# Keys and values projected in one plain fp32 product instead of three with high and low parts, with the work around it put in another order

### Which function is being tuned?

```python
# x: (8, 256, 512); every batch has a context length kv_len and a table of 257 pages of 16 rows
q, k, v = x @ Wq.T, x @ Wk.T, x @ Wv.T          # 8 query heads, 4 key and value heads, 64 wide
q, k = rope(rms(q) * (1 + q_scale), pos), rope(rms(k) * (1 + k_scale), pos)
k_blocks[page, :, off], v_blocks[page, :, off] = k, v     # rows are written through the page table
attn = softmax(scores over the last 256 positions) @ v_all
attn = attn @ Wo.T
# 4-bit weights: (w_q - 7.5) * scale, in blocks of 64, plus a low-rank part
y1 = relu(attn @ w_up.T + b_up + attn @ up_a @ up_b)
out = x + y1 @ w_down.T + b_down + y1 @ down_a @ down_b
```

### What was edited?

Tokens and weights of keys and values stay in fp32 (four token tiles now have a buffer each), and `project_rows` issues one product per quarter of the depth. ScalarE's high copies and VectorE's low parts of both are gone; ScalarE only copies the transposed tokens out. Second, the order on the engines differs: the second query tile's projection and copy, the sines and the table load come earlier, fewer filler products stand ahead of the queries and more behind them, and VectorE finishes the first two key tiles and the queries' low part ahead of the third tile's rotation. Third, the last quarter of the fourth tile's projection comes behind the first pair of scores, and its copy and sums of squares come behind the first and second exponential.

```diff
-KL_TILES = KQ * (G // 2)
+KL_TILES = KQ - 1 + G // 2
...
# GpSimd
             key_factor(1, 3)
+            mask_of(0)
             key_factor(2, 4)
-            mask_of(0)
...
# ScalarE
-            for k in range(KD - 1):
-                kv_weights_high(k)
...
-            token_high(0)
-            kv_weights_high(KD - 1)
             queries_out(0)
-            query_sums(0, range(H // 2))
-            token_high(1)
-            query_sums(0, range(H // 2, H))
-            raw_rows(0)
-            token_high(2)
+            query_sums(0, range(H // 4))
+            tokens_out(0)
+            queries_out(1)
+            query_sums(0, range(H // 4, H))
             act.wait_ge(angles, 1)
...
+            tokens_out(1)
             nc.scalar.activation(warm[:, 1:2], half_pi[:], ACT.Exp)
+            raw_rows(0)
             key_sums(0)
+            tokens_out(2)
             raw_rows(1)
-            token_high(3)
             key_sums(1)
+            tokens_out(3)
...
+            positions_before()
             raw_rows(2)
             key_sums(2)
-            positions_before()
             query_high(0)
-            queries_out(1)
             for t in range(KQ):
                 key_high(t)
-            raw_rows(3)
-            key_sums(3)
...
                 if i < HEADS:
                     exp(i)
+                if i == LAST_KEYS - 3:
+                    raw_rows(KT - 1)
+                if i == LAST_KEYS - 2:
+                    key_sums(KT - 1)
...
# VectorE: weights_low(0 to 3) and token_low(0 to 3) are gone from among the angles
-            token_low(2)
             cosines(1)
             key_cosines(0)
             cosines(0)
             query_product(qm1, "C", cos_ready, qm1_ready)
             rotate_keys(0)
             query_product(qm2, "S", sin_ready, qm2_ready)
+            scale_keys(0)
+            rotate_queries()
+            keep_old_keys(0)
             key_cosines(1)
-            rotate_queries()
-            token_low(3)
-            scale_keys(0)
             rotate_keys(1)
-            keep_old_keys(0)
+            scale_keys(1)
+            keep_old_keys(1)
+            query_low(0)
+            turn_scales(0)
             key_cosines(2)
             key_sines(2)
-            scale_keys(1)
+            key_low(0, slice(0, G // 2))
             rotate_keys(2)
-            keep_old_keys(1)
+            key_low(1, slice(0, G // 2))
             scale_keys(2)
-            query_low(0)
-            turn_scales(0)
             for m in range(G // 2):
-                for t in range(KQ):
-                    key_low(t, slice(m, m + 1))
+                key_low(KQ - 1, slice(m, m + 1))
...
# TensorE
-            keep_busy(kv_bank[0], 9)
+            keep_busy(kv_bank[0], 2)
...
-                    mm = products(kv_bank[t][:], hi_lo([x[t % 2][:, k, :] for x in xgT], [w[:, k, :] for w in wkvs]), k == 0, k == KD - 1)
+                    mm = nc.tensor.matmul(kv_bank[t][:], xgT[t][:, k, :], wkv_raw[:, k, :], start=(k == 0), stop=(k == KD - 1))
...
-            for k in range(KD - 1):
+            for k in range(KD):
                 project_queries(0, range(k, k + 1))
                 project_queries(1, range(k, k + 1))
-            project_queries(0, range(KD - 1, KD))
-            keep_busy(kv_bank[0], 2)
+            keep_busy(kv_bank[0], 4)
             transpose_tokens(0)
-            project_queries(1, range(KD - 1, KD))
+            keep_busy(kv_bank[0], 3)
             project_rows(0, range(2))
...
             transpose_queries(0)
-            project_rows(3, range(2))
+            project_rows(3, range(1))
             transpose_keys(0)
+            project_rows(3, range(1, 2))
+            transpose_keys(1)
             project_rows(3, range(2, 3))
-            transpose_keys(1)
-            pe.wait_ge(k_sums, G * 2)
-            pe.wait_ge(row_out, 2)
             transpose_keys(2)
-            project_rows(3, range(3, KD))
-            keep_busy(pt_bank[1], 2)
...
                 if pair == 0:
-                    keep_busy(pt_bank[1], 7)
+                    project_rows(3, range(3, KD))
+                    keep_busy(pt_bank[1], 3)
```

More of the change, by code:

```diff
@@ L156, in build @@
         xT_raw, wq_raw = sp_("xT_raw", [P, KD, T]), sp_("wq_raw", [P, KD, D])
[L157 to L161, removed]
+        wkv_raw = sp_("wkv_raw", [P, KD, ROW])
         xg = sp_("xg", [P, KT, D])
@@ L165, in build @@
         e.close()
-        xgT = [[sp_(f"xgT{p}{i}", [P, KD, P], F32R) for i in range(2)] for p in "HL"]
+        xgT = [sp_(f"xgT{i}", [P, KD, P]) for i in range(KT)]
         old = sp_("old", [P, TT, ROW])
@@ L217, in build @@
         angles, trig_ready, qk_scales, cos_ready, sin_ready = [sem(n) for n in ("angles", "trig_ready", "qk_scales", "cos_ready", "sin_ready")]
[L218 to L221, removed]
+        q_ready, kv_ready, xgT_ready, xgT_out = [sem(n) for n in ("q_ready", "kv_ready", "xgT_ready", "xgT_out")]
+        q_out, q_sums, q_rstd, qm1_ready, qm1_pool, qm2_ready, qm2_pool, qr_ready, qr_pool = [
+            sem(n) for n in ("q_out", "q_sums", "q_rstd", "qm1_ready", "qm1_pool", "qm2_ready", "qm2_pool", "qr_ready", "qr_pool")]
         row_out, k_sums, k_rstd, km1_ready, km2_ready, kr_ready, kn_ready, rows_ready, values_ready = [
@@ L407, in _ @@
             key_factor(1, 3)
+            mask_of(0)
             key_factor(2, 4)
-            mask_of(0)
             query_product(qm1, "C", 1, qm1_pool)
-            query_product(qm2, "S", 1, qm2_ready)
+            query_product(qm2, "S", 1, qm2_pool)
             key_sines(KT - 1)
@@ L415, in _ @@
             pool.wait_ge(qm1_pool, 1)
-            pool.wait_ge(qm2_ready, TT)
+            pool.wait_ge(qm2_pool, 1)
             a, b, o = [v.rearrange("p (h e d) -> p h e d", h=H, e=2) for v in (qm1[1][:], qm2[1][:], qrot[:])]
@@ L469, in _ @@
             nc.scalar.activation(cand[:], cand_bank[:, 0:2 * CAND], ACT.Copy).then_inc(cand_out, 1)
-            def kv_weights_high(k):
-                act.wait_ge(wkv_in[k // 2], 16)
-                nc.scalar.activation(wkvs[0][:, k, :], wkv_raw[:, k, :], ACT.Copy).then_inc(wkvh, 1)
-            for k in range(KD - 1):
-                kv_weights_high(k)
             def queries_out(t):
@@ L488, in query_sums, with tokens_out @@
                     nc.scalar.activation(sq[:, at], qrow[t][:, at], ACT.Square, accum_out=ms[:, KT + t, h:h + 1]).then_inc(q_sums, 1)
-            def token_high(t):
+            def tokens_out(t):
                 act.wait_ge(xgT_ready, t + 1)
-                if t >= 2:
-                    act.wait_ge(kv_ready, t - 1)
                 for ks in token_parts(t):
-                    nc.scalar.activation(xgT[0][t % 2][:, ks, :], transposed_tokens(t, ks.start)[:, ks, :], ACT.Copy).then_inc(xgh, 1)
+                    nc.scalar.activation(xgT[t][:, ks, :], transposed_tokens(t, ks.start)[:, ks, :], ACT.Copy).then_inc(xgT_out, 1)
             def raw_rows(t):
@@ L737, in _ @@
             then(nc.vector.tensor_scalar(keep_old[:], best[:], 0.0, None, ALU.is_equal))
[L740 to L748, removed]
             dve.wait_ge(new_idx, 2)
@@ L756, in _ @@
             dve.wait_ge(cst_in, 16)
-            weights_low(0)
             until(batch)
@@ L760, in _ @@
                                                  gb_f[:].unsqueeze(2).to_broadcast([P, KT, B]), ALU.is_equal))
-            weights_low(1)
             until(batch)
@@ L769, in _ @@
             position = then(nc.vector.tensor_tensor(pos_f[:, TT:NA], kvg[:], gt_i[:], ALU.add))
-            token_low(0)
             until(position)
@@ L774, in _ @@
                                                  cst[:, C_INV:C_INV + HALF].unsqueeze(1).to_broadcast([P, NA, HALF]), ALU.mult))
-            weights_low(2)
             until(angle)
             angle = then(nc.vector.tensor_scalar(turns[:], ang[:], 1.0 / TWO_PI, RND, ALU.mult, ALU.add))
-            weights_low(3)
             until(angle)
@@ L781, in _ @@
             until(angle)
-            for i, part in enumerate(two_pi_parts()):
+            for part in two_pi_parts():
                 angle = then(nc.vector.scalar_tensor_tensor(out=ang[:], in0=turns[:], scalar=-part, in1=ang[:], op0=ALU.mult, op1=ALU.add))
-                if i == 1:
-                    token_low(1)
                 until(angle)
@@ L1036, in transpose_tokens @@
                 if t > 0:
-                    pe.wait_ge(xgl, parts_done(max(t - 2, 0)))
+                    pe.wait_ge(xgT_out, parts_done(max(t - 2, 0)))
                 for k in range(KD):
@@ L1043, in project_rows @@
                 if t > 0:
-                    pe.wait_ge(xgl, parts_done(t))
+                    pe.wait_ge(xgT_out, parts_done(t))
                 if t == KT - 1:
@@ L1048, in project_rows @@
                     if t == 0:
-                        pe.wait_ge(xgl, 1 + k // 2)
-                    pe.wait_ge(wkvl, k + 1)
```

(4 more changed lines are left out.)

### Where does the old version spend its time?

The page is one execution under the profiler, slowest core; times in us unless marked ns, Lnnn a source line. Parts: engine busy times, 40 slices in busy tenths (PEclk is TensorE's granted clock), DMA queues, the critical chain, the costliest instruction groups (busy, mean ns, idle before and its releaser), DMA issues.

```text
span 124.4 us, 2243 instructions; the slowest of 8 cores (122.3 to 124.4 us)
## 1 busy us (share of the span) xinstructions
PE 117.8 (95%) x752; PEld 100.7 (81%) x752; DVE 104.4 (84%) x237; ACT 68.1 (55%) x199; POOL 61.9 (50%) x67
## 2 busy tenths in 40 slices
PE   6999997997999999998999999999999999999990
PEld 6994565775688888888988999999999999988860
DVE  1879885899989687999898879999999999999032
ACT  4010584999587799997944557444444144441000
POOL 3303671888999139990682442333333846531000
PEclk9999999999999999999999999999999999999999
DMA  4899567499999000999940000445455400000004
GB/s 95 221 300 291 203 166 195 150 317 337 333 361 269 26 0 0 303 262 307 321 166 3 0 0 5 166 157 179 161 158 186 166 13 0 0 0 5 0 1 167
DMA packets 5915, 18.63 MB, mean 150 GB/s; under 512 B 688, under 2 KB 1328, under 8 KB 5520
## 3 DMA queue, kind: packets, MB, share of 16 engines
q1 hardware_dynamic: 5136, 16.69, 41.6%
q0 software_dynamic: 480, 1.57, 4.5%
q10 hardware_dynamic: 288, 0.22, 0.6%
HBM read 17.96 MB, written 0.52 MB: 149 GB/s over the span
## 4 chain that ended last, share of the span: by engine, by line
PE 76%; DVE 7%; POOL 5%; issue 5%; ACT 4%; another core or an unknown queue 1%; DVEq 0%; POOLq 0%
PE bank L1003 46%; PE bank L1020 5%; PE bank L1030 5%; PE bank L1148 5%; PE bank L1012 4%; PE bank L1130 3%; PE bank L1118 3%; POOL rstd L366 2%; DVE sm L907 2%; ACT sq L488 2%; PE bank L1214 2%; POOL km L373 1%; POOL rope_S L400 1%; PE bank L1071 1%
## 5 line engine op out<-in xcount | busy, mean ns | idle before, releaser
L442 POOL TENSOR_TENSOR low<-full,high 128x512 fp32r<-128x512 f32 x16 | 21.0, 1314 | 30.0 <-ACT high L584 30.0
L584 ACT ACTIVATE high<-full 128x512 fp32r<-128x512 f32 x32 | 19.7, 632 | 22.4 <-DVE full L936 22.4
L941 DVE TENSOR_TENSOR low<-full,high 128x512 fp32r<-128x512 f32 x16 | 23.9, 1495 | 0.0
L1003 PE MATMUL bank<-x1H,high 128*128 128x256 f32 x64 | 18.4, 288 | 0.0
L1003 PE MATMUL bank<-x1H,low 128*128 128x256 f32 x64 | 18.0, 281 | 0.0
L1003 PE MATMUL bank<-x1L,high 128*128 128x256 f32 x64 | 17.9, 280 | 0.0
L936 DVE SCALAR_TENSOR_TENSOR full<-int,s_up 128x512 f32<-128x512 int32 x16 | 16.5, 1030 | 0.0
L1003 PEld LDWEIGHTS bank<-x1H,high 128*128 128x128 f32 x64 | 12.1, 188 | 1.0 <-POOL low L442 0.5
L1003 PE MATMUL bank<-high,x2H 128*128 128x512 f32 x32 | 12.6, 395 | 0.0
L1003 PE MATMUL bank<-high,x2L 128*128 128x512 f32 x32 | 12.6, 394 | 0.0
L1003 PE MATMUL bank<-low,x2H 128*128 128x512 f32 x32 | 12.6, 394 | 0.0
(11 more groups left out here) (175 smaller groups left out, 281.3 us busy)
## 6 DMA issues: line engine op xcount, KB each, us to landing
int<-w_steps SPq DMA_DIRECT2D x16, 512.0 KB, 9.4
wkv_raw<-wkv SPq DMA_DIRECT2D x2, 512.0 KB, 9.6
upB_raw<-up_b SPq DMA_DIRECT2D x1, 1024.0 KB, 7.0
s_up<-s_up_in SPq DMA_DIRECT2D x1, 1024.0 KB, 9.9
wo_raw<-wo SPq DMA_DIRECT2D x1, 1024.0 KB, 7.2
xT_raw<-xT SPq DMA_DIRECT2D x2, 256.0 KB, 4.6
wq_raw<-wq SPq DMA_DIRECT2D x2, 256.0 KB, 6.0
wq_raw<-wq SPq DMA_DIRECT2D x1, 512.0 KB, 8.0
```

The costliest lines, as they stand in the source:

```text
L442: nc.gpsimd.tensor_tensor(low_w, full_w, high_w.bitcast(F32), ALU.subtract).then_inc(low_up, 1)
L584: nc.scalar.activation(half_of(slots[j % SLOTS][HIGH], half), half_of(slots[j % SLOTS][FULL], half), ACT.Copy).then_inc(high, 1)
L941: nc.vector.tensor_tensor(low_w, full_w, high_w.bitcast(F32), ALU.subtract).then_inc(low_dn, 1)
L1003: mm = nc.tensor.matmul(dst, w, m, start=(first and i == 0), stop=(last and i == len(pairs) - 1))
```

### What were the times without the change?

| what | before |
|---|---|
| time, median of 3 runs | 126.13 us (125.75 to 126.14) |
| the profiled execution: its own time | 126.19 us |
| its span on the slowest core | 124.4 us (122.3 to 124.4 over the cores) |
| busy TensorE, VectorE, ScalarE, GpSimd | 117.8, 104.4, 68.1, 61.9 us |
| granted TensorE clock, cores 0 to 7 | 0.987 to 1.000 of full speed |

### What did the forecast say?

The prediction took TensorE, busy for 95% of the span, as the bound, and summed 126.13 + 0.3 (later first scores) + about 0.6 of the fourth tile's 1.0 us delay to 127.0 us, range 125.0 to 128.4 us.

### Faster or slower?

Run time went up by 5.5%.

The changed kernel takes 132.92 us (132.58 to 134.52, 4 executions) against 126.13 us (125.75 to 126.20): 1.0553 times the time before, 95% interval 1.0503 to 1.0603. The profiled execution took 133.22 us; its slowest core has a span of 131.4 us, and the eight cores lie between 128.9 and 131.4 us. All ratios leave disturbed executions out, so one can differ from the quotient of two medians.

A forecast was written before the change was run, and what follows sets the result against it.

The forecast's parts named there:

- The third tile's projection would end about as early as before: Keys' and values' projection, third tile: ends near 28.1 us against 28.2 before, dearer products offset by relieved waits and fewer fillers.
- The product's price: TensorE, per quarter: plain fp32 0.86 us against 0.70 for three fp32r products; about 1.9 us ahead of third tile's end.
- relieved waits: TensorE, second tile: angles ready an estimated 6 us sooner relieve waits of about 1.1 us.
- fewer fillers ahead of the queries: TensorE's beginning: seven fillers fewer start the queries' projection about 1.5 us sooner; later fillers give back about 1.1.
- From the third tile's copy to the first scores: 6.4 us: From third tile's projection to first scores: 6.4 us against 6.1 before, so scores start 0.2 to 0.3 us later.
- VectorE held by the queries' low part: VectorE: third tile's rotation stands behind the queries' low part, which waits for ScalarE's squares; within the 6.4 us.
- The fourth tile would come 1.0 us later, of which 0.6 reach the end: Behind first scores: fourth tile's copy and squares between exponentials delay its transposition about 1.0 us; about 0.6 counted.
- Of the delay at the fourth tile only a part would reach the end: After fourth tile's transposition: TensorE busy without a gap 40 to 48 us, yet about 0.6 of 1.0 us counted for fillers.

### Why was the prediction wrong?

The forecast was 127.0 us, 125.0 to 128.4 us, slower with a chance of 0.55. The measured time is 132.92 us, 1.055 times the time before. The direction was right and the size was not: 0.9 us was forecast, and 6.8 us were lost.

**The main cause** is the new order of the work, not the new arithmetic. The kernel before with the plain fp32 products alone took 128.23 us, 2.2 us more than the kernel before; the changed kernel with three of its orders put back, and the plain products kept, took 127.83 us. So the three orders cost about 5 us together: VectorE's rotation of the third key tile behind the queries' low part, the fourth tile's work behind the first scores, and TensorE's beginning, with seven fillers fewer ahead of the queries and five more behind them. The first two work through one another: TensorE comes to stand for 3.02 us, and its clock falls to half just where moved work lies.

- *The third tile's projection would end about as early as before.* It did not. The projection of three tiles takes 11.86 us in place of 10.51 on the median core, 1.35 us more. The product's price was right: 0.86 us a quarter in place of 0.70 for three fp32r products, 1.9 us over 12 quarters. The Trainium skill (FP8 and Floating Point Precision, TensorE Precision Notes) counts four passes for a true fp32 product; the trace roughly agrees, if one fp32r product of 0.23 us is one pass, which no run here shows: 0.86 us are 3.7 of them. Two credits were too large. For relieved waits the prediction took 1.1 us, as on the one core that I read, and the median core got 0.55 (1.9 less 1.35). For fewer fillers ahead of the queries it took 1.5 us, less 1.1 given back; the first query product came only 1.0 us sooner (7.97 us against 8.96, medians of the cores), and the projection began 0.12 us later. The sum was wrong besides: 28.2 + 1.9 - 1.1 - 0.4 is 28.6 us and not the 28.1 that the prediction wrote, so by its own terms the forecast should have been 0.5 us higher, still far below the measured time.
- *From the third tile's copy to the first scores: 6.4 us.* Measured 7.78 us on the median core, against 5.70 before. The mechanism, VectorE held by the queries' low part, was right: with the rotation put ahead of it the stretch fell to 5.96 us. Its size was not. The estimate has no term for a slower VectorE operation, and the rotation's second half took 1.34 us in place of 0.28, beside a GpSimd product of 1.31 us.
- *The fourth tile would come 1.0 us later, of which 0.6 reach the end.* This step failed most. The stretch from the first scores to the fourth tile's transposition takes 7.91 us in place of 5.37, 2.54 us more. Half of it is the clock: with TensorE's wait filled by 12 filler products, and nothing else changed, the stretch was 6.59 us. The other 1.2 us are the moved work: with it put ahead of the scores the stretch was 5.42 us on the one core whose clock stayed full, and 5.42 to 5.44 us on all eight cores of the kernel with the three orders put back. The prediction priced the moved work and put the clock at nothing: it has no term for what TensorE does after it has stood still.
- *Of the delay at the fourth tile only a part would reach the end.* All of it did: from that transposition to the end every kernel takes 84.7 us on the median core. The same paragraph of the prediction said that TensorE is busy there without a gap, and I discounted the delay nevertheless.
- *The slowest core.* I read one core. In the changed kernel the cores' first product of keys and values lies at 16.73 to 18.98 us, and the latest core waits 0.64 and 1.26 us for its queries' weights and then has seven fillers on its path. With the old beginning put back alone the time fell to 131.57 us, 1.35 us less, and the latest core's start came at 17.30 us. A fallen clock is not what made this kernel's late cores late: it was 1.00 on all eight up to 21 us. With the same short beginning and the rotation put first, two of three late cores did have a low clock in the queries' projection.

What stays open: whether fewer fillers also make the first weights land later. A first query product later than 9.46 us was seen on 4 of the 32 cores profiled with two fillers ahead of the queries, and on none of the 32 with nine; that may be chance. No run separates the GpSimd collision from VectorE's order: with the rotation first it moved to the scaling (1.41 us) and did not go away. And the kernel with the three orders put back was profiled in its quickest execution (126.90 us), while others took up to 128.54 us, so its last microsecond was not seen in a trace.

### What carries over to other kernels?

Ask of every reordering how long the matrix engine will stand still, and price the products behind the hole at half the clock as well as at the full one: here 3 us of waiting cost 1.3 us more behind it. Read the start on all cores before taking fillers away, as the slowest core sets the time; and when an engine is relieved, look at what it will now collide with. Where the rest of the kernel is saturated, every microsecond lost ahead of it arrives at the end undiminished.

### What did the runs show of the hardware that was not expected?

- VectorE operations with both inputs in SBUF took up to five times as long when they started just after a GpSimd operation on 128x256 elements or more: rotation of 128x128 up to 1.34 us and not 0.28, scaling of 128x256 up to 1.41 us and not 0.42. A low part of 128x256, whose one input is in PSUM, kept its 0.41 us beside the same GpSimd product (34.40 us in the changed kernel). Beside GpSimd's power on 128x4 elements, 1.01 us long, the rotation kept its 0.28 us. In the kernel before it was the mask on GpSimd that was longer, 1.82 us and not 1.01.
- The length of an idle stretch alone did not decide TensorE's clock. It was 0.50 from 39 to 42 us behind a stretch of 3.02 us. With the fourth tile's work put ahead of the scores, a stretch of 2.17 us left it at 1.00 on core 3, while on core 0 of the same execution a stretch of 2.17 us too was followed by fillers at half speed (3.54 us for 14 records in place of 1.89). With the rotation put first, core 2 waited 3.14 us for its first weights and its clock stayed at 1.00.
- Filler products in a wait kept the clock without making the wait longer (7.74 us in place of 7.78 from the third tile's copy to the first scores).
